# Splitting the coefficient chain of a graph layer in two halves, and loading its first batch by chunks

## What was changed

The scale and shift of the features are laid out and worked out in two halves, chunks 0 and 1 and chunks 2 and 3. The statistics of the last batch are taken for two chunks at a time, each followed by its half of the chain; GpSimd's spreading of the coefficients is halved likewise. ScalarE makes the affine maps of chunks 0, 1 and 3 of the first two row batches (it made 3 of 8), VectorE that of chunk 2 (it made 5 of 8). Their target moves to slots 4 and 5, which held the weights' parts, and rows 6 and 7 are loaded to the slots used before, after the last product. Batch 0 is loaded in three parts for x and three for adj, in turn, and converted chunk by chunk in turn. The first warm-up has 17 rounds where it had 22.

```diff
-        ab = sb("scale_shift", [P, E, 2, C])
-        abb = sb("scale_shift_of_batch", [P, 2, C, B])
+        ab = sb("scale_shift", [P, 2, E, 2, C // 2])
+        abb = sb("scale_shift_of_batch", [P, 2, 2, C // 2, B])
...
-        AFF_DVE = (2, 3)
+        RING0 = 4
...
-            return X0 + p - 2 if p >= 2 else OUT0 + B - 2 + p
+            if p < 2:
+                return OUT0 + B - 2 + p
+            return T0 + p - 6 if p in (6, 7) else X0 + p - 2
...
-            sp.dma_start(slot(x_stage), x_by4[0]).then_inc(loaded_x0, 16)
-            for t in range(2):
-                sp.dma_start(slot(a_stage, 2 * t, 2), adj_by4[0, :, t * 2 * H:(t + 1) * 2 * H]).then_inc(loaded_a0[t], 16)
+            for t, (c, n) in enumerate(((0, 1), (1, 1), (2, 2))):
+                cols = slice(c * H, (c + n) * H)
+                sp.dma_start(slot(x_stage, c, n), x_by4[0, :, cols]).then_inc(loaded_x0[t], 16)
+                sp.dma_start(slot(a_stage, c, n), adj_by4[0, :, cols]).then_inc(loaded_a0[t], 16)
...
-            sp.wait_ge(o_full, C * (B - 1))
-            load_rows(6)
-            load_rows(7)
-
             sp.wait_ge(o_full, C * B)
-            load_rows(4)
-            load_rows(5)
+            for p in range(4, 8):
+                load_rows(p)
...
-            for c in range(3):
-                chunk_hi(xhi0, x_stage, c, loaded_x0, xhi_done)
-            for c in range(2):
-                chunk_hi(ahi0, a_stage, c, loaded_a0[0], ahi_done)
-            chunk_hi(xhi0, x_stage, 3, loaded_x0, xhi_done)
-            for c in range(2, C):
-                chunk_hi(ahi0, a_stage, c, loaded_a0[1], ahi_done)
+            for c in range(C):
+                chunk_hi(xhi0, x_stage, c, loaded_x0[min(c, 2)], xhi_done)
+                chunk_hi(ahi0, a_stage, c, loaded_a0[min(c, 2)], ahi_done)
...
+            root(0)
             act.wait_ge(coef_done, 1)
-            affine(0)
-            affine(1)
-            act.wait_ge(aff_a, 2 * C - sum(AFF_DVE))
+            affine(0, 0)
+            affine(0, 1)
+            affine(1, 0)
+            affine(1, 1)
+            root(1)
+            act.wait_ge(coef_done, 2)
+            affine(0, 3)
+            affine(1, 3)
+            act.wait_ge(aff_a, 6)
             rows(0)
...
-            x_chunk_lo(0, 0, xlo0, xhi0, x_stage)
-            x_chunk_lo(0, 1, xlo0, xhi0, x_stage)
-            a_chunk_lo(0, 0, alo0, ahi0, a_stage)
-            a_chunk_lo(0, 1, alo0, ahi0, a_stage)
-            for c in range(2, C):
+            for c in range(C):
                 x_chunk_lo(0, c, xlo0, xhi0, x_stage)
                 a_chunk_lo(0, c, alo0, ahi0, a_stage)
...
-            bn(B - 1, B - 1, held=early[B - 1])
...
+            def last_sums(h):
+
+                cs, n = slice(2 * h, 2 * h + 2), B - 1
+                for c in range(2 * h, 2 * h + 2):
+                    dve.wait_ge(o_full, C * n + c + 1)
+                    nc.vector.bn_stats(st6[:, c, :], early[n][c]).then_inc(bn_done, 1)
...
+            def coefficients(h):
...
+                link(nc.vector.tensor_tensor(avg[:, :, :, cs], tot[:, :, :, cs], share, ALU.add))
+                mean_e, sq_e, var_e = avg[:, :, 0, cs], avg[:, :, 1, cs], var[:, :, cs]
+                link(nc.vector.tensor_tensor(var_e, mean_e, mean_e, ALU.mult))
+                nc.vector.tensor_tensor(var_e, sq_e, var_e, ALU.subtract).then_inc(var_done, 1)
...
+                dve.wait_ge(std_done, h + 1)
+                scale, shift = ab[:, h, :, 0], ab[:, h, :, 1]
+                link(nc.vector.reciprocal(std[:, :, cs], std[:, :, cs]))
...
+            for h in range(2):
+                last_sums(h)
+                coefficients(h)
+            dve.wait_ge(coef_done, 2)
+            affine(0, 2)
+            affine(1, 2)
...
             pe.wait_ge(const_set, 1)
-            warm_up(22)
+            warm_up(17)
...
                 if first:
-                    pe.wait_ge(aff_v, sum(AFF_DVE[:q + 1]))
-                    pe.wait_ge(aff_a, C * (q + 1) - sum(AFF_DVE[:q + 1]))
+                    pe.wait_ge(aff_v, q + 1)
+                    pe.wait_ge(aff_a, 5 + q)
```

More of the change, by code:

```diff
@@ L125, in build @@
         loaded_router, loaded_bn = sem("loaded_router"), sem("loaded_bn")
-        loaded_x0 = sem("loaded_x0")
-        loaded_a0 = [sem(f"loaded_a0_half{t}") for t in range(2)]
+        loaded_x0 = [sem(f"loaded_x0_part{t}") for t in range(3)]
+        loaded_a0 = [sem(f"loaded_a0_part{t}") for t in range(3)]
         loaded_x1, loaded_a1 = sem("loaded_x1"), sem("loaded_a1")
@@ L146, in build @@
         var_done, std_done = sem("var_done"), sem("std_done")
-        coef_done = sem("coef_done")
+        coef_done, spread_done = sem("coef_done"), sem("spread_done")
         loaded_row = [sem(f"loaded_row{p}") for p in range(B)]
@@ L168, in row_slot, with coef @@
         def row_slot(p):
-            return X0 + p - 2 if p >= 2 else OUT0 + B - 2 + p
+            if p < 2:
+                return OUT0 + B - 2 + p
+            return T0 + p - 6 if p in (6, 7) else X0 + p - 2
+        def coef(s, c, j):
+            return abb[:, c // 2, s, c % 2, j:j + 1]
         block = ctx.enter_context(nc.Block())
@@ L292, in _, with spread @@
             load_w(B - 1, last=True)
[L295 to L304, removed]
+            def spread(h):
+                n = E * C * (B - FIRST)
+                share = prod[:, h * n:(h + 1) * n].rearrange("p (e s b) -> p e s b", e=E, s=C)
+                target = abb[:, h, :, :, 0:B - FIRST].rearrange("p s c b -> p (s c) b")
+                pool.wait_ge(coef_done, h + 1)
+                nc.gpsimd.tensor_tensor(
+                    share, ab[:, h].rearrange("p e s c -> p e (s c)").unsqueeze(3).broadcast_to([P, E, C, B - FIRST]),
+                    mask[:, :, 0:B - FIRST].unsqueeze(2).broadcast_to([P, E, C, B - FIRST]), ALU.mult).then_inc(spread_step, 1)
+                for e in range(1, E):
+                    pool.wait_ge(spread_step, (E - 1) * h + e)
+                    nc.gpsimd.tensor_tensor(target, target if e > 1 else share[:, 0], share[:, e],
+                                            ALU.add).then_inc(spread_done if e == E - 1 else spread_step, 1)
+            spread(0)
+            spread(1)
             def affine(p):
@@ L310, in affine @@
                 for c in range(C):
-                    nc.gpsimd.tensor_scalar(slot(T0 + q, c), slot(OUT0 + j, c), abb[:, 0, c, j:j + 1], abb[:, 1, c, j:j + 1],
+                    nc.gpsimd.tensor_scalar(slot(RING0 + q, c), slot(OUT0 + j, c), coef(0, c, j), coef(1, c, j),
                                             ALU.mult, ALU.add).then_inc(aff_p, 1)
@@ L331, in _ @@
             pool.wait_ge(share_set, 1)
-            pool.wait_ge(coef_done, 2)
+            pool.wait_ge(spread_done, 2)
             for j in range(B):
@@ L429, in _, with root, affine @@
             nc.scalar.activation(junk[:, :], o_bank[C - 1][:, :], ACT.Copy).then_inc(o_kept, 1)
-            act.wait_ge(var_done, 1)
-            nc.scalar.activation(std[:, :, :], var[:, :, :], ACT.Sqrt, bias=eps[:, 0:1]).then_inc(std_done, 1)
-            def affine(p):
+            def root(h):
+                cs = slice(2 * h, 2 * h + 2)
+                act.wait_ge(var_done, h + 1)
+                nc.scalar.activation(std[:, :, cs], var[:, :, cs], ACT.Sqrt, bias=eps[:, 0:1]).then_inc(std_done, 1)
+            def affine(p, c):
                 j = order[p]
-                for c in range(AFF_DVE[p], C):
-                    nc.scalar.activation(slot(T0 + p, c), early[j][c], ACT.Identity,
-                                         bias=abb[:, 1, c, j:j + 1], scale=abb[:, 0, c, j:j + 1]).then_inc(aff_a, 1)
+                nc.scalar.activation(slot(RING0 + p, c), early[j][c], ACT.Identity, bias=coef(1, c, j),
+                                     scale=coef(0, c, j)).then_inc(aff_a, 1)
             def final(p):
@@ L665, in link, with affine @@
                 dve.wait_ge(coef_step, count[0])
-            def affine(p):
+            def affine(p, c):
                 j = order[p]
[L670 to L674, removed]
+                nc.vector.tensor_scalar(slot(RING0 + p, c), early[j][c], coef(0, c, j), coef(1, c, j),
+                                        ALU.mult, ALU.add).then_inc(aff_v, 1)
             dve.wait_ge(top1_done, B)
@@ L720, in _ @@
-            dve.wait_ge(coef_done, 1)
-            affine(0)
-            affine(1)
+            def last_sums(h):
[3 more added lines that the diff above has]
+                    nc.vector.bn_stats(st6[:, c, :], early[n][c]).then_inc(bn_done, 1)
+                m, v = (st6[:, cs, :].rearrange("p c (h s) -> p c h s", h=2)[:, :, :, t] for t in (1, 2))
+                dve.wait_ge(bn_done, C * n + 2 * h + 2)
+                nc.vector.tensor_tensor(half_sq[:, cs, :], m, m, ALU.mult).then_inc(half_step, 1)
+                nc.vector.tensor_tensor(mv[:, n, 0, cs], m[:, :, 0], m[:, :, 1], ALU.add).then_inc(mv_done, 1)
+                dve.wait_ge(half_step, 2 * n + 2 * h + 1)
```

(32 more changed lines are left out.)

## What the kernel has to compute

```python
B, N, H, E = 16, 512, 512, 4            # from the inputs
scores = x.mean(axis=1) @ router_w + router_b
top1 = argmax(scores, axis=-1)          # one expert for each graph
support = einsum('bnh,bhk->bnk', x, expert_w[top1])
out = einsum('bnm,bmk->bnk', adj, support)
# batch norm over all graphs of one expert
s, ss = segment_sum(out.sum(1), top1), segment_sum((out * out).sum(1), top1)
cnt = maximum(graphs_of_expert * N, 1)
mean, var = s / cnt, ss / cnt - mean * mean
y = (out - mean[top1]) * rsqrt(var[top1] + 1e-5) * gamma[top1] + beta[top1]
result = layernorm(x + relu(y))         # over the features, eps 1e-5
```

## Where the time went without the edit

| what | value |
|---|---|
| median of 3 runs | 444.38 us |
| the profiled execution's own time | 443.74 us |
| span of its profile | 441.9 us |
| TensorE matmul busy | 401.8 us (91%) |
| VectorE busy | 356.6 us (81%) |
| ScalarE busy | 236.3 us (53%) |
| GpSimd busy | 126.8 us (29%) |
| TensorE, waits for others in the first 60 us, start left out | 0.5 us |
| granted TensorE clock, 0 to 380 us | full in the stretches looked at |
| granted TensorE clock, 380 to 400 and 400 to 420 us | 0.91 and 0.83 |
| VectorE busy, 380 to 400 us | 20.00 of 20.00 us |
| DMA share, 368 to 380 us | 0.38 |

### One profiled run, no edit

One profiled execution on the slowest core, in us unless ns is written; L12 is line 12 of the kernel. 1 busy time (PEld: TensorE's weight loads), 2 busy tenths in 40 slices (PEclk: granted clock), 3 DMA queues, 4 the chain that ended last, 5 costly groups with the idle time before them and its releaser, 6 DMA issues.

```text
span 441.9 us, 6736 instructions
## 1 busy us (share of the span) xinstructions
PE 401.8 (91%) x1912; PEld 336.4 (76%) x1912; DVE 356.6 (81%) x827; ACT 236.3 (53%) x481; POOL 126.8 (29%) x160
## 2 busy tenths in 40 slices
PE   8999999999999999999999999999999997555640
PEld 8887888888888888888888888888888886445630
DVE  3788697878787878787878787878788489999995
ACT  5536254545454545454545454545452406899995
POOL 0040524040404040404040403030300005999960
PEclk9999999999999999999999999999999999989785
DMA  7920743525252525252525252525252754899998
GB/s 296 362 105 1 268 162 142 190 96 190 95 190 95 190 95 190 95 190 95 190 95 190 95 190 95 190 95 190 95 190 95 274 213 188 295 415 426 425 420 292
DMA packets 13260, 85.09 MB, mean 193 GB/s; under 512 B 1600, under 2 KB 1600, under 8 KB 3392
## 3 DMA queue, kind: packets, MB, share of 16 engines
q1 hardware_dynamic: 10944, 68.18, 40.6%
q0 software_dynamic: 2304, 16.78, 10.7%
HBM read 68.18 MB, written 16.78 MB: 192 GB/s over the span
## 4 chain that ended last, share of the span: by engine, by line
PE 79%; DVE 15%; issue 2%; DMA 2%; ACT 1%; DVEq 0%; POOLq 0%; POOL 0%; SPq 0%
PE bank L769 27%; PE bank L771 26%; PE bank L770 26%; DVE arena L732 7%; DVE arena L747 5%; DMA arena<-adj_t_dram 2%; DVE alo L497 1%; DVE arena L673 1%; PE bank L776 0%; DVE xlo L497 0%; ACT router_rows L472 0%; DVE row_stats L740 0%; PE bank L900 0%; ACT arena L448 0%; DVE bn_parts L585 0%
## 5 line engine op out<-in xcount | busy, mean ns | idle before, releaser
L769 PE MATMUL bank<-ahi,xhi 128*128 128x512 f32 x256 | 101.5, 396 | 0.5 <-DVE alo L497 0.5
L771 PE MATMUL bank<-ahi,xlo 128*128 128x512 f32 x256 | 99.9, 390 | 0.0
L770 PE MATMUL bank<-alo,xhi 128*128 128x512 f32 x256 | 99.7, 389 | 0.0
L769 PE MATMUL bank<-thi,whi 128*128 128x512 f32 x240 | 93.6, 390 | 0.0
L771 PE MATMUL bank<-thi,wlo 128*128 128x512 f32 x240 | 93.5, 389 | 0.0
L770 PE MATMUL bank<-tlo,whi 128*128 128x512 f32 x240 | 93.4, 389 | 0.0
L263 POOL DMA_DIRECT2D arena<-w_dram x16 | 9.2, 576 | 265.0 <-issue 265.0
L377 ACT ACTIVATE thi<-bank 128x512 fp32r<-128x512 f32 x64 | 37.7, 596 | 79.3 <-PE bank L771 78.8
L536 DVE TENSOR_TENSOR tlo<-bank,thi 128x512 fp32r<-128x512 f32 x64 | 43.5, 687 | 29.4 <-ACT thi L377 29.4
L497 DVE TENSOR_TENSOR xlo<-arena,xhi 128x512 fp32r<-128x512 f32 x64 | 42.4, 718 | 27.9 <-ACT xhi L346 22.8
L366 ACT ACTIVATE whi<-arena 128x512 fp32r<-128x512 f32 x60 | 32.9, 620 | 56.7 <-DMA arena<-w_dram 56.7
(11 more groups left out here) (96 smaller groups left out, 537.7 us busy)
## 6 DMA issues: line engine op xcount, KB each, us to landing
arena<-x_dram SPq DMA_DIRECT2D x32, 1024.0 KB, 4.8
arena<-w_dram POOLq DMA_DIRECT2D x16, 1024.0 KB, 5.1
arena<-adj_t_dram SPq DMA_DIRECT2D x15, 1024.0 KB, 4.8
out_dram<-arena SPq DMA_DIRECT2D x13, 1024.0 KB, 8.3
out_dram<-arena SPq DMA_DIRECT2D x12, 256.0 KB, 3.4
router_rows<-router_dram SPq DMA_DIRECT2D x1, 1026.0 KB, 11.8
arena<-adj_t_dram SPq DMA_DIRECT2D x2, 512.0 KB, 7.1
gamma_beta<-gamma_beta_dram SPq DMA_DIRECT2D x1, 16.0 KB, 8.4
```

Of the source, the lines that this page charges most:

```text
L769: nc.tensor.matmul(dst, shi, mhi, start=start, stop=False)
L770: nc.tensor.matmul(dst, shi, mlo, start=False, stop=False)
L771: return nc.tensor.matmul(dst, slo, mhi, start=False, stop=stop)
```

## Forecast, written ahead of the run

TensorE was taken to bound the kernel from first to last product, then a serial chain of small VectorE operations, then VectorE's row stage. The sum was 444.4 - 1.3 (head) + 0.6 (tail) = 443.7 us, range 442.6 to 445.3.

## Measured

Slower: a run takes 0.59% more time than it did.

The changed kernel takes 447.13 us (median of 8 runs, 446.44 to 448.89), the kernel before 444.74 us in the same sessions (8 runs, 444.37 to 445.52). The ratio is 1.0059, interval 1.0048 to 1.0070: 0.6% slower, about 2.6 us. The profiled execution took 447.75 us, its span is 445.5 us.

The account below looks back on a forecast made before the run.

Parts of the forecast that it names:

- the head: Start of the kernel, up to the first product: shorter warm-up and smaller first transfers were to gain 1.3 us.
- the tail: Behind the last product: statistics, chain run twice, affine maps and first transposes were to lose 0.6 us.
- the forecast's base: Time of the kernel before, from which the forecast's sum starts: 444.4 us.
- Five fewer rounds and earlier chunks let the first product start 1.3 us sooner: Head: five fewer warm-up rounds save 1.15 us, and chunk 0 converted by 6 to 7 us removes the 0.16 us gap.
- 13 slow and 4 fast rounds: First warm-up: 22 rounds in 8.04 us taken as about 13 slow and 9 fast, the five dropped ones being fast.
- Nothing behind it eats it up: After the first product: the head's 1.3 us is kept, as TensorE waits for no weights later.
- The chain runs twice on the same engine, and the rows begin 0.6 us later: Tail: chain ends at 369.25, some 2.4 us later; fewer affine maps give time back, rows start at 371.1 instead of 370.50.
- the way to the other side: Before the transposes: TensorE's longer pause drops its clock, rows start 2 to 3 us later, kernel 445.8 us; slower: 0.13.
- The later loads fall into idle DMA time: Row stage: the later loads of rows 6 and 7 fall into idle DMA time; no term in the sum.

## Review

### Why the prediction was wrong

The forecast was 443.7 us (442.6 to 445.3), slightly faster; the kernel takes 447.13 us, 1.0059 times the kernel before. Two steps failed: the head was said to gain 1.3 us and loses 0.9 us, and the tail was said to lose 0.6 us and loses 1.4 to 2.1 us. (The kernel before measured 444.74 us in the end, 0.3 us over the forecast's base.) The causes are the six small transfers of batch 0, and the chain of coefficients run twice.

- **Five fewer rounds and earlier chunks let the first product start 1.3 us sooner: right in direction.** It starts at 7.82 us instead of 9.45, 1.63 us sooner. The reason given was only half right: in the changed kernel's trace the 17 rounds take 5.46 us, not the 6.9 us that 13 slow and 4 fast rounds would give, and the conversion of chunk 0, done at 7.76 us, sets the start and not the warm-up.
- **"Nothing behind it eats it up": the step that failed in the head.** Only the weights were looked at. The next thing that TensorE needs is the adj of batch 1, which lands at 17.26 us in the kernel before, with less than 2 us to spare: its first low part is done at 18.6, and TensorE is through with batch 0 at 20.4. In the changed kernel it lands at 19.68 us and TensorE waits 1.62 us for it. The lag is 0.59 us at the first product of batch 1 and grows to 1.27 us at the last product of the stage, as later conversions and then batch 0's weights come late too. With the changed head alone on the kernel before, the time was 1.0020 times that of before (1.0009 to 1.0031), with the same stamps. With the large transfers put back, and 17 rounds and the new order of conversions kept, the last product ended where it did before.
- **Why it lands late.** The first four of batch 0's six transfers bring pieces of 2 KB to each partition, the other two 4 KB, and in 2 to 8 us the DMA engines moved 1.27 MB at a busy share of 0.83, where whole rows and halves moved 1.90 MB. With x and adj in halves (4 KB pieces) it was 1.65 MB and the landing 18.07 us. Three tiny loads put in front of batch 1's transfers instead, so that its adj was issued 1.55 us later with the old pieces, left the landing at 17.25 us and the time at 0.9999 times that of before: the later issue is not the cause. Smaller pieces fit all traces; the number of batch 0's transfers changed together with them in every run, so the two are not told apart. An estimate from the windows: 0.63 MB less by 8 us is 1.7 us at the 376 GB/s of 8 to 20 us in the kernel before, of the 2.42 us; the rest is open. The Trainium skill, in "DMA: Bandwidth & Descriptors", section "Measured (HBM→SBUF, 128 partitions, SWDGE, issued from GpSimd)", says to batch transfers to 1 MiB or more. The rows of this case, issued from SyncE, agree in direction: ScalarE could start on the first 256 KB of x at 5.71 us, and on the whole megabyte of before at 5.79 us.
- **The chain runs twice on the same engine, and the rows begin 0.6 us later: right in the mechanism, 0.34 us in the trace.** VectorE is busy with the expert sums until 361.5 us, so the first half cannot start while products are running. Half the width did not halve the time: 3.11 and 3.08 us against 3.32 us for the whole. Coefficients come 2.1 us later (at 370.27 us instead of 366.87, with 1.27 us the head's), and the new sharing of the affine maps gives 1.8 us back to the first row. The Trainium skill, in "VectorE: DVE Perf Modes", section "Rules for kernel authors", says to minimize the number of chained operations; the three chain times agree.
- **The tail as a whole loses the 0.6 us that its first row loses: the step that failed in the tail.** With the three large transfers put back, so that the last product ends where it did, the kernel takes 1.0047 times the time of before (1.0027 to 1.0068), and with x and adj of batch 0 in halves, where it also ends there, 1.0032 (1.0018 to 1.0046): 1.4 to 2.1 us, not 0.6. The forecast gave GpSimd no term. GpSimd's first affine map waits for the transposes of the first row batch, and these begin 1.4 us later, counted from the start of the second warm-up; the map starts 1.0 us later where the clock held, close to the 1.1 us that the kernel with the pause filled loses in the timed runs, and 1.7 and 2.2 us later where it fell. From that map on, the traces with the old and the split tail take the same time, 63.0 and 62.8 us in the mean to the last full normalization. This is read from the stamps; no run moved GpSimd's start alone.
- **The clock, named as the way to the other side, is a part of it.** TensorE stands idle for 2.41 us ahead of the first transposes instead of 1.00 us. In two of three traces with this pause the granted clock in 370 to 374 us was 0.66 and 0.58, and the time from the first row to the first normalization grew from 4.95 to 5.51 and 5.87 us; in the changed kernel's own trace the clock held, and it was 4.96 us. The rows did not start 2 to 3 us later, as that way had it, but 0.34 to 0.39 us later in every trace. With ten more warm-up rounds behind the last product the pause shrank to 0.18 us, the clock held, and the ratio was 1.0025 (1.0016 to 1.0034), an interval that overlaps the two above. The Trainium skill, in "TensorE: Matmul & The Clock Gate", section "What's actually happening", says that activity releases the throttle, which is the default; the traces agree in direction, with 1.00 where the pause was filled and 0.66 and 0.58 where it was not, but one trace with the same pause held 1.00.
- **"The later loads fall into idle DMA time": they cost nothing.** With the moved slots and the late loads alone on the kernel before, the ratio was 0.9996 (0.9983 to 1.0008).

**The main cause of the measured outcome** is that both parts of the change do more steps to start earlier, at places where something else decides when the work can start. In the tail, the larger part, the second pass of the chain buys nothing: the transposes begin 1.4 us later and GpSimd's affine maps with them, 1.4 to 2.1 us in all, of which 1.1 us stay with TensorE's pause filled. In the head, pieces of 2 KB delay the adj of batch 1 by 2.42 us, past its slack: 0.9 us by the timed runs, 1.25 us at the last product. The parts, 1.0020 and 1.0032 to 1.0047, add up to the 1.0059 of the whole within their intervals.

**What stays open.** The traces cannot say how much of the row stage's own length belongs to the change. From the first normalization to the last full one 57.8 us passed in the profiled run before, and 58.7, 59.4 and 59.1 us in the three other traces with the old tail; with the split tail it was 60.0, 58.4, 59.7 and 59.4 us. From the third row batch on, VectorE's normalization of one batch takes 1.45 to 2.2 us, and how it falls together with GpSimd's affine maps differs from trace to trace. The scatter is as large as what is looked for, and the profile before was the shortest of all, so the 2.2 us between the two profiled executions cannot be put down to the change. Open is also which of the two, the chain run twice or the new sharing of the affine maps, costs what: no run has them apart.

### What to carry to other kernels

Before the first work of a kernel is started earlier, look at the next transfers behind it and how much slack they have: here, splitting the first transfers into small pieces delayed the adj of batch 1, queued behind them, by 2.42 us. The chain of small operations here cost by their number and hardly by their width (3.1 us at half of it, 3.3 us at the whole), so splitting one pays only if its engine is idle while the first half could run. When a stage begins, look at when each engine of it can start and not only the one that is busiest: here the first row came 0.34 us later, and GpSimd's first map 1.0 us. When a wait in front of TensorE grows, dummy products can fill it: here this kept the clock, for 0.3 to 1.0 us.

### What the runs showed that was not expected

- The first microseconds of the small-piece load were far slower than the later ones. Between 4 and 5 us the DMA engines of the changed kernel were busy all the time and moved 88 GB/s in 46 packets of 2 KB or less; between 6 and 7 us they moved 318 GB/s in 165 packets. Why the first ones are slow is open: in the kernel before there is also a weak stretch, 217 GB/s in 6 to 7 us, when adj in 4 KB pieces begins. The changed kernel's windows:

```profile
4.00:5.00 1.00, 1.00 (x10) 1.00 (x10) 0.00 (x0) 0.00 (x0) 0.00 (x0) 1.00 1.03 88
6.00:7.00 1.00, 0.70 (x7) 0.51 (x5) 0.63 (x1) 0.93 (x2) 0.00 (x0) 1.00 0.97 318
10.00:12.00 2.00, 1.90 (x8) 1.24 (x7) 1.23 (x2) 0.82 (x2) 0.00 (x0) 1.00 1.01 422
```

- The first warm-up's rate differs between executions. In both kernels TensorE does nothing but warm-up from 1.25 us on; before, 6 or 7 instructions run in each microsecond until 7 us and 11 between 8 and 9, after, already 10 between 4 and 5 and 12 between 5 and 6. The clock column reads 1.00 in all of these, so here, at the start of the span, the rate has to be read and not the column.
- A later issue cost nothing here: 1.55 us later on the queue, and the same landing to 0.01 us.
